# Attention with a routed expert layer on eight cores: expert weight loads spread over the attention stage, expert outputs gated early and added in DRAM by indirect DMA

**Profile.** One profiled execution on the slowest core, in us unless ns is written; L12 is line 12 of the kernel. 1 busy time (PEld: TensorE's weight loads), 2 busy tenths in 40 slices (PEclk: granted clock), 3 DMA queues, 4 the chain that ended last, 5 costly groups with the idle time before them and its releaser, 6 DMA issues.

```text
span 1399.0 us, 21928 instructions; the slowest of 8 cores (1390.5 to 1399.0 us)
## 1 busy us (share of the span) xinstructions
PE 981.9 (70%) x5701; PEld 378.5 (27%) x5784; DVE 727.3 (52%) x1018; ACT 608.2 (43%) x740; POOL 551.2 (39%) x576
## 2 busy tenths in 40 slices
PE   0379999999692008888888988888888884144553
PEld 0134444444340002233223232222322321011211
DVE  0266676587541007886656665666666562124332
ACT  0444464455330006775655655655555552211211
POOL 2044554556882203333324242242422324624344
PEclk9989999999896557999999999999999997578677
DMA  9934354276469894143426243252422615944333
GB/s 192 219 110 144 115 167 152 92 197 135 90 92 173 167 192 102 48 105 102 113 74 165 70 129 99 72 156 69 137 89 81 140 52 163 329 164 120 113 115 103
DMA packets 131374, 179.90 MB, mean 129 GB/s; under 512 B 65976, under 2 KB 86584, under 8 KB 128960
## 3 DMA queue, kind: packets, MB, share of 16 engines
q1 hardware_dynamic: 116784, 126.28, 31.7%
q0 software_dynamic: 14480, 52.22, 17.5%
HBM read 145.30 MB, written 58.36 MB: 146 GB/s over the span
## 4 chain that ended last, share of the span: by engine, by line
PE 45%; issue 10%; DMA 10%; DVE 10%; ACT 9%; POOL 7%; SPq 6%; another core or an unknown queue 2%; ACTq 0%; DVEq 0%; POOLq 0%
PE pbt L725 12%; PE p L564 8%; ACT s_sb L905 7%; PE p L677 7%; PE p L698 6%; PE p L607 5%; SPq L439 4%; DMA s_sb<-zsp 4%; DVE s_sb L1179 4%; PE p L817 3%; DMA s_sb<-vsp 3%; DMA s_gb_bc<-gb 2%; DVE s_we L1015 2%; POOL s_sb L1406 1%
## 5 line engine op out<-in xcount | busy, mean ns | idle before, releaser
L905 ACT ACTIVATE s_sb<-p 128x1024 bf16<-128x1024 f32 (+3 forms) x418 | 365.3, 926 | 253.7 <-PE p L677 250.1
L1406 POOL TENSOR_TENSOR s_sb<-s_sb,s_masks 128x256 bf16<-128x256 bf16 x256 | 172.2, 694 | 438.3 <-ACT s_sb L905 305.6
L1179 DVE CAST s_sb<-p 128x1024 bf16<-128x1024 f32 (+3 forms) x222 | 220.3, 993 | 174.4 <-PE p L677 171.7
L677 PE MATMUL p<-s_sb 64*128 64x512 bf16 (+3 forms) x1280 | 205.1, 359 | 147.4 <-DMA s_sb<-vsp 94.1
L698 PE MATMUL p<-s_sb 128*64 128x512 bf16 (+3 forms) x1280 | 191.5, 368 | 18.1 <-POOL s_sb L1406 11.3
L725 PE MATMUL pbt<-s_we,s_sb 128*128 x584 | 183.0, 380 | 18.5 <-issue 12.3
L564 PE MATMUL p<-s_we 128*128 128x512 bf16 x747 | 178.7, 392 | 9.6 <-DVE s_sb L1039 7.2
L817 PE MATMUL p<-s_sb 128*128 128x512 bf16 x250 | 82.7, 499 | 123.2 <-DMA s_sb<-zsp 118.1
L1183 DVE TENSOR_TENSOR s_sb<-s_sb 128x1024 bf16<-128x1024 bf16 (+3 forms) x222 | 146.2, 659 | 23.5 <-DVE s_sb L1179 0.5
L677 PEld LDWEIGHTS p<-s_sb 64*128 64x128 bf16 x1280 | 57.4, 94 | 278.7 <-issue 270.6
L607 PE MATMUL p<-s_we 128*128 128x512 bf16 x496 | 120.4, 398 | 9.0 <-DVE s_we L1015 7.7
(11 more groups left out here) (107 smaller groups left out, 874.8 us busy)
## 6 DMA issues: line engine op xcount, KB each, us to landing
yrows<-s_sb SPq DMA_DIRECT2D x78, 256.0 KB, 2.1
s_we<-x SPq DMA_DIRECT2D x32, 512.0 KB, 7.0
s_we<-we POOLq DMA_DIRECT2D x8, 2048.0 KB, 24.9
s_we<-rope SPq DMA_DIRECT2D x8, 1024.0 KB, 6.7
ksp<-s_sb SPq DMA_DIRECT2D x32, 256.0 KB
vsp<-s_sb SPq DMA_DIRECT2D x32, 256.0 KB
s_sb<-ksp SPq DMA_DIRECT2D x8, 1024.0 KB
s_sb<-vsp SPq DMA_DIRECT2D x8, 1024.0 KB
```

Of the source, the lines that this page charges most:

```text
L677: mm = E.matmul(ptri[i % 3][:, u * 512 + off:(u + 1) * 512], kTw[w % 2][64 * u:64 * u + 64, kb * 128:(kb + 1) * 128], qT[n % 4][64 * u:64 ...
L905: E.activation(both_heads(pat[i % 6], off), both_heads(ptri[i % 3][:, :], off), AF.Square).then_inc(s_act, 1)
L1179: E.tensor_copy(P, both_heads(ptri[i % 3][:, :], off)).then_inc(s_cpy, 1)
L1406: E.tensor_tensor(B, B, masks[:, mask * 128:(mask + 1) * 128] .rearrange("p q -> p () q").broadcast_to([128, 2, 128]), ALU.mult).then_inc( ...
```

**Old kernel.**

| what | value |
|---|---|
| time, median of three runs | 1407.29 us (1401.22 to 1407.72) |
| the profiled execution | 1400.84 us; span of its slowest core 1399.0 us |
| projection stage, until TensorE goes idle | about 430 us |
| TensorE idle before the first attention step | 94.1 us |
| attention and expert chunks | about 522 to 1172 us |
| closing loop, with what leads into it | about 1172 to 1399 us |
| TensorE, VectorE, ScalarE, GpSimd busy | 70%, 52%, 43%, 39% |
| granted TensorE clock by stretch: 70-450, 450-480, 480-560, 560-1150, 1150-1399 us | 0.92, 0.50, 0.60, 0.99 to 1.00, 0.67 to 0.76 |
| busy share of the DMA engines, 450-480 and 700-900 us | 0.95 at 178 GB/s, 0.36 at 102 GB/s |
| busiest fortieth of the span | 329 GB/s |
| median from issue to landing | expert weights 24.9 us, gather of 128 rows 4.0, store of an H chunk 2.1, gather of expert rows 21.7, z of a block 5.1 |

**Reference program.**

```python
xn = layernorm(x)                                  # x: (4, 4096, 1024) f32
q, k, v = (split(xn @ W.T + b) for W, b in ...)    # 16 heads of 64
q, k = rope(rmsnorm(q)), rope(rmsnorm(k))
scores = einsum('bqhd,bkhd->bhqk', q, k)
pattern = square(scores / 64) * causal             # no softmax
z = einsum('bhqk,bkhd->bqhd', pattern, v)
s = xn + z @ Wo.T
logits = xn @ gate_w.T + gate_b                    # 8 experts, the top 2 are kept
gate = softmax(where(top2, logits, -inf))
y = sum over e of gate[e] * (xn @ expert_w[e] + expert_b[e])
out = x + s * silu(y)
```

**Modification.** The chunks now run from group 84 to 290. Seven of the eight expert loads move from the end of the projection stage to attention groups 4, 14, ... 64. Each slot of the routing table holds a token and its gate; padding slots point to extra rows. The evacuation of an H chunk multiplies by the gate, and an indirect DMA on GpSimd's queue adds the 128 rows to their tokens' sums in DRAM, which ScalarE's queue has set to zero during the projections. The sums (half the bytes of the earlier gathers) are read by plain loads on SyncE's queue from six groups after the last chunk on. In the closing loop the load of z no longer stands behind the final sum of an earlier block, the output is stored from another buffer, and VectorE does one addition where it did two gated ones.

```diff
-CH_FROM, CH_TO = 60, 316
...
+CH_FROM, CH_TO = 84, 290
...
-y_d = dt("yrows", [NTILE * 128, D], F32)
...
+y_d = [dt(f"ysum{i}", [SO + 128, 512], F32) for i in range(2)]
...
+first_y = max(b for b in range(NB) if chunk_at[b]) + 6
...
+zero = f32(sb2, 27680, 1024)
...
-def store_y(E, c):
-    k, half = chunks[c][1:]
-    j = int(n_half[c]) - 1
-    E.wait_ge(s_me, c + 1)
-    E.dma_start(out=y_d[k * 128:(k + 1) * 128,
-                        half * 512:(half + 1) * 512],
-                in_=yst[j % 2]).then_inc(s_yo[j % 2], 16)
+def load_sum(E, rc):
+    for half in range(2):
+        E.dma_start(out=y1[rc][:, half * 512:(half + 1) * 512],
+                    in_=y_d[half][rc * 128:(rc + 1) * 128, :]
+                    ).then_inc(s_yg[rc // 4], 16)
+
...
-        if b >= 2:
-            for c in chunk_at[b - 2]:
-                if chunks[c][0] == "H":
-                    store_y(E, c)
+
+        if b == first_y:
+            E.wait_ge(s_mh, 2 * NTILE)
+            for i in range(2):
+                E.wait_ge(s_yo[i], 16 * NTILE)
+        if first_y <= b < first_y + RCO:
+            load_sum(E, b - first_y)
...
-    for rc in range(RCO):
-        E.dma_start(
-            out=zrc[rc % 2].rearrange("p (c r) -> p c r", c=C2),
-            in_=zsp_d[:, :, rc * 128:(rc + 1) * 128].rearrange(
-                "c p r -> p c r")).then_inc(s_zr[rc % 2], 16)
...
+    for rc in range(2):
+        load_zrc(E, rc)
+    for rc in range(3):
+        load_xc(E, rc)
+    for rc in range(RCO + 1):
+        if rc + 2 < RCO:
+            E.wait_ge(s_o, rc + 1)
+            load_zrc(E, rc + 2)
         if rc >= 1:
             m = rc - 1
             E.wait_ge(s_fin, m + 1)
             E.dma_start(out=out_d[m * 128:(m + 1) * 128, :],
-                        in_=xc[m % 3]).then_inc(s_out[m % 3], 16)
...
-        if rc + 2 < RCO:
-            E.wait_ge(s_o, rc + 1)
...
+                        in_=y2[m]).then_inc(s_out[m % 3], 16)
+            if m + 3 < RCO:
+                load_xc(E, m + 3)
...
-        if j >= 2:
-            E.wait_ge(s_yo[j % 2], 16 * (j // 2))
-        E.copy(yst[j % 2], pmo).then_inc(s_me, 1)
+        if k >= 1:
+            E.wait_ge(s_yo[half], 16 * k)
+        E.activation(yst[half], pmo, AF.Copy, scale=gate_of(k)
+                     ).then_inc(s_me, 1)
...
+        if tiles[n] == (1, "K", 0):
+            E.wait_ge(s_z0, 1)
+            for half in range(2):
+                E.dma_start(
+                    out=y_d[half][SO:SO + 128, :],
+                    in_=zero[:, 0:512]).then_inc(s_az, 16)
+            E.dma_start(out=xn_d[SO:SO + 128, :],
+                        in_=sb2[:, 27680:28704]).then_inc(s_az, 16)
+        if g in (1, 2) and kind == "K" and q in (1, 3):
+            E.dma_start(
+                out=y_d[g - 1][(q // 2) * 1024:(q // 2 + 1) * 1024, :]
+                .rearrange("(r p) d -> p r d", p=128),
+                in_=zero[:, 0:512].rearrange("p d -> p () d")
+                .broadcast_to([128, 8, 512])).then_inc(s_az, 16)
...
-        if j >= 2:
-            E.wait_ge(s_yo[j % 2], 16 * (j // 2))
-        E.tensor_copy(yst[j % 2], pmo).then_inc(s_me, 1)
+        if k >= 1:
+            E.wait_ge(s_yo[half], 16 * k)
+        E.tensor_single_scalar(yst[half], pmo, gate_of(k), ALU.mult
+                               ).then_inc(s_me, 1)
...
-        E.scalar_tensor_tensor(y1[rc], y1[rc], g12[:, rc:rc + 1],
-                               p45[:, :], ALU.mult, ALU.add
-                               ).then_inc(s_t1, 1)
-        E.wait_ge(s_t1, rc + 1)
-        E.scalar_tensor_tensor(y1[rc], y2[rc],
-                               g12[:, RCO + rc:RCO + rc + 1],
-                               y1[rc], ALU.mult, ALU.add
-                               ).then_inc(s_t2, 1)
+        E.tensor_tensor(y1[rc], y1[rc], p45[:, :], ALU.add
+                        ).then_inc(s_t2, 1)
...
+def add_rows(E, c):
+
+    k, half = chunks[c][1:]
+    E.wait_ge(s_me, c + 1)
+    E.indirect_dma_start(
+        out=y_d[half][:, :],
+        out_offset=bass.IndirectOffsetOnAxis(
+            ap=sidx[:, 2 * k:2 * k + 1], axis=0),
+        in_=yst[half], in_offset=None, compute_op=ALU.add
+    ).then_inc(s_yo[half], 16)
...
-        if tiles[n] == (NG - 2, "V", 1):
-            E.wait_ge(s_xn, RC)
-            cast_expert(E, 4)
-            cast_expert(E, 5)
-        if tiles[n] == (NG - 1, "V", 0):
-            E.wait_ge(s_pj, 2 * last_k + 2)
-            cast_expert(E, 0)
-            E.wait_ge(s_rot, 4 * NKQ)
-            cast_expert(E, 6)
-            E.wait_ge(s_add, 2 * NKQ)
-            cast_expert(E, 7)
...
-    cast_expert(E, 1)
-    cast_expert(E, 3)
+    E.wait_ge(s_rot, 4 * NKQ)
+    E.wait_ge(s_add, 2 * NKQ)
...
+    E.wait_ge(s_az, 16 * 7)
...
+    cast_at = {4 + 10 * i: e
+               for i, e in enumerate((0, 1, 3, 4, 5, 6, 7))}
...
+        if b in cast_at:
+            cast_expert(E, cast_at[b])
...
-        if b == min(group_of[NCH - 1] + 4, len(chunk_at) - 1):
-            E.wait_ge(s_mh, 2 * NTILE)
-            for i in range(2):
-                E.wait_ge(s_yo[i], 16 * NTILE)
-            for rc in range(RCO):
-                for j, to in ((rc, y1[rc]), (RCO + rc, y2[rc])):
-                    E.indirect_dma_start(
-                        out=to, out_offset=None, in_=y_d[:, :],
-                        in_offset=bass.IndirectOffsetOnAxis(
-                            ap=idx[:, j:j + 1], axis=0)
-                    ).then_inc(s_yg[rc // 4], 16)
+        for c in chunk_at[b - 2] if b >= 2 else []:
+            if chunks[c][0] == "H":
+                add_rows(E, c)
...
-        E.tensor_tensor(xc[rc % 3], y2[rc], xc[rc % 3], ALU.add
+        E.tensor_tensor(y2[rc], y2[rc], xc[rc % 3], ALU.add
```

More of the change, by code:

```diff
@@ L19 @@
 WE_BASE = 16512
-CH_FROM, CH_TO = 60, 316
-RT_DD, RT_MK, RT_GD, RT_PRE, RT_IDX, RT_END = 12, 13, 19, 21, 33, 36
+CH_FROM, CH_TO = 84, 290
+RT_DD, RT_MK, RT_GD, RT_PRE, RT_IDX, RT_END = 12, 13, 19, 21, 34, 37
 def make_cfg(S=4096, D=1024, NH=16, NE=8):
@@ L68, in build_program @@
     rt_d = dt("rtab", [128, 128], F32, kind="ExternalInput")
-    ti_d = dt("tokid", [128, RCO], U32, kind="ExternalInput")
+    ti_d = dt("tokid", [128, 4 * RCO], U32, kind="ExternalInput")
+    s0_d = dt("slots0", [NTILE * 128, 2], U32, kind="ExternalInput")
     qsp_d = dt("qsp", [C2, 128, SO], BF16)
@@ L74, in build_program @@
     zsp_d = dt("zsp", [C2, 128, SO], BF16)
-    xn_d = dt("xnrows", [SO, D], BF16)
-    slot_d = dt("slots", [NTILE * 128, 1], U32)
-    y_d = dt("yrows", [NTILE * 128, D], F32)
+    xn_d = dt("xnrows", [SO + 128, D], BF16)
+    slot_d = dt("slots", [NTILE * 128, 2], U32)
+    y_d = [dt(f"ysum{i}", [SO + 128, 512], F32) for i in range(2)]
     out_d = dt("out", [SO, D], F32, kind="ExternalOutput")
@@ L193, in build_program @@
         rtab = sbt("rtab", 128, F32)
-        tokid = sbt("tokid", RCO, U32)
+        tokid = sbt("tokid", 4 * RCO, U32)
         st_rs = sbt("st_rs", RC, F32)
@@ L211, in build_program @@
         idx = sbt("idx", 2 * RCO, U32)
-        sidx = sbt("sidx", NTILE, U32)
+        sidx = sbt("sidx", 2 * NTILE, U32)
         tex = sbt("tex", NTILE, U32)
@@ L306, in build_program @@
                              "prefix"))
-        s_zf, s_sca, s_sid = sem("slots_zero"), sem("slots"), sem("ld_slots")
+        s_zf, s_sca, s_sid = sem("slots_set"), sem("slots"), sem("ld_slots")
+        s_z0, s_az = sem("zeros"), sem("sums_zeroed")
         s_gT, s_gt = sem("gate_turned"), sem("gate_T")
@@ L326, in build_program, with gate_of @@
         s_eb, s_o = sem("bias_mm"), sem("o_mm")
-        s_t1, s_t2, s_sil, s_xr, s_s, s_pr, s_fin = (
-            sem(n) for n in ("gate_1", "gate_2", "silu", "xn_row", "s_row",
+        s_t2, s_sil, s_xr, s_s, s_pr, s_fin = (
+            sem(n) for n in ("gated_y", "silu", "xn_row", "s_row",
                              "gated", "final"))
         s_out = [sem(f"out{i}") for i in range(3)]
+        def gate_of(k):
+            return sidx[:, :].bitcast(F32)[:, 2 * k + 1:2 * k + 2]
         def both_heads(t, off):
@@ L392, in store_z, with load_zrc, load_xc @@
                         in_=zst[n % 2]).then_inc(s_zout[n % 2], 16)
-        def store_y(E, c):
-            k, half = chunks[c][1:]
-            j = int(n_half[c]) - 1
-            E.wait_ge(s_me, c + 1)
-            E.dma_start(out=y_d[k * 128:(k + 1) * 128,
-                                half * 512:(half + 1) * 512],
-                        in_=yst[j % 2]).then_inc(s_yo[j % 2], 16)
+        def load_sum(E, rc):
[3 more added lines that the diff above has]
+                            ).then_inc(s_yg[rc // 4], 16)
+        def load_zrc(E, rc):
+            E.dma_start(
+                out=zrc[rc % 2].rearrange("p (c r) -> p c r", c=C2),
+                in_=zsp_d[:, :, rc * 128:(rc + 1) * 128].rearrange(
+                    "c p r -> p c r")).then_inc(s_zr[rc % 2], 16)
+        def load_xc(E, rc):
+            E.dma_start(out=xc[rc % 3], in_=x_d[rc * 128:(rc + 1) * 128, :]
```

(53 more changed lines are left out.)

**Estimate beforehand.** Two stretches where TensorE waits, before attention and in the closing loop, bound the change; attention between them is paced by TensorE with its evacuations. 1407 - 72 - 99 + 22 = 1258 us, range 1230 to 1310.

**Effect.** Faster: a run takes 9.3% less time than it did.

The kernel after takes 1278.84 us (median of four, 1269.58 to 1299.03) where the kernel before takes 1407.51: the ratio is 0.907, with a 95% interval of 0.898 to 0.916. Ratios here compare runs in which both dies ran at the same clock; medians of some kernels include others, so the stages are read from the profiles. The profiled execution took 1286.69 us, its slowest core 1285.1; the profiled executions, before and after, are 114 us apart, the medians 128.7.

What follows compares the result with a forecast made beforehand.

Steps and rivals of the forecast that it cites:

- The gap before attention: Before attention: without seven expert loads ahead of K and V, TensorE's wait of 94.1 us falls to 22, a gain of 72.
- The closing loop: After attention: z fetched during the previous block's products; sixteen blocks at 6.5 us, 128 in place of 227, a gain of 99.
- Attention: the step that failed: In attention: denser chunks, more chunk-free groups and weight loads cost some 19 us, zeroing the sums 3; both estimates.
- a later theory of 27 us: Attention, old kernel with chunks at groups 84 to 290: 50 more chunk-free groups leave TensorE idle 27 us more.
- The strongest way to a slower kernel: Attention: DRAM additions of some 10.5 us hold up ScalarE or VectorE 4.5 us in 39 tiles; about 1430 us; slower 0.03.

**Why the prediction was right.**

The forecast was 1258 us in a range of 1230 to 1310; 1278.84 was measured. The side and the two places of the gain were right. In the stages of the profiles the gap before attention came out as forecast, the closing loop gained 31 us more than forecast and attention lost 65 us more. That the loop's error took back half of attention's was luck, and the range was wide enough for the rest.

**Main cause.** The kernel is 128.7 us faster (1407.51 to 1278.84) above all because the time from the last attention scores to the end fell from 232.5 to 102.4 us. Three pieces of that were measured. The new order of the closing loop, put alone into the old kernel, took 64.8 us off this stage and brought the whole to 0.952 of its time: z no longer waits for the final sum of an earlier block. Moving the expert loads and chunks forward as well, so that the expert gathers are issued inside attention, took another 46.2 off it (167.7 to 121.5); but 33.8 us came back inside attention, where TensorE waited while they were issued. Adding in DRAM and reading the sums by plain loads took the last 19.1 (to 102.4). The stages ahead of it net a loss: 71.2 us gained before attention, 87.4 lost in it. Over the whole span of the slowest core these three steps took 63.5, 31.1 and 19.3 us off (1399.0, 1335.5, 1304.4, 1285.1), so the order of the loop alone is more than half of the gain.

**The gap before attention: right in size.** The forecast was that, without seven weight loads in front of K and V, TensorE's wait of 94.1 us would shrink to about 22, a gain of 72. It became 18.6 us, and the first scores started 71.2 us earlier.

**The closing loop: right in mechanism, undersized.** The step was sixteen blocks of 6.5 us, 128 us in all in place of 227. A block took 4.82 us, less than the 5 to 7 that the forecast allowed, bound by GpSimd's two operations (2.35 and 2.36 us): the products, 5.15 us in the old kernel, took 3.63 on the chain late in the new loop, at a granted clock of 0.89 in this stage in place of 0.70 before (both lie between the levels of 0.50 and 1.00; TensorE was busy 70% of the stage in place of 41%). That rise of the clock was not in the forecast. From the start of the last score product to the end 130 us were gained where 99 were forecast. (A pair of blocks took 20.7 to 22.7 us in the old kernel, not 20 to 21 as the forecast read it.)

**Attention: the step that failed.** The term said that denser chunks, chunk-free groups and weight loads beside attention would cost some 19 us, and zeroing 3; the additions in DRAM stood in it at nothing. Attention took 87.4 us longer (644.7 to 732.1). It divides as follows:
- 44.4 us were given back to the moved weight loads. With the chunks of the old kernel moved to groups 84 to 290 and nothing else changed, the 84 groups ahead of the first chunk took 125.5 us; with the loads beside them, 169.9. VectorE waited 42.0 us, in two pieces, for the small rows that scale z; in the new kernel with the seven loads left out that wait was gone and the groups took 127.3. So of the 71.2 us gained before attention more than half came back as this wait. Together with the gathers inside attention this is why the moved loads with the new window, put alone into the old kernel, gained only some 30 us on cores 0 to 3 (median span 1363.8 in place of 1393.9), though they started attention about 70 us earlier, and nothing in the time of the slowest core (1411.01 us), which was late before attention.
- 34.9 us belong to the indirect additions: 21.6 from the first to the last transposing chunk, 13.3 behind it, where an addition took 19.15 us behind the load of Wo on the same queue. With plain stores in their place both went, and the kernel took 1248.77 us. The gathers that they replace are no better at this spot: with loads and loop order changed but rows still gathered, TensorE waited 33.8 us while GpSimd issued 32 gathers, and the span was 19.3 us longer than with the additions.
- 8.1 us are the window of the chunks: the old kernel with its chunks alone moved to groups 84 to 290 took 1.0056 of its time. This part the forecast's 19 us would have covered; a later theory of 27 us for it fell.

The Trainium skill's page "DMA: Bandwidth & Descriptors" (section "Queues, rings and completion order") says that each DMA engine takes packets from the queues in turn. The wait of 42.0 us that goes away with the loads, though these stand on another queue than the small rows, agrees with engines so shared.

**The strongest way to a slower kernel** was real in kind only. It held that the additions would keep their buffers too long, 4.5 us in each of 39 tiles, or 175 us. The buffers were waited for 41.6 us in all (28.0 on ScalarE, 13.6 on VectorE), in eight waits.

Left open: what part of the additions' cost is the buffers, what part GpSimd's longer issue and what part the clock, since plain stores change all three. From 640 to 1060 us TensorE waited 4.3 us for GpSimd's masks with additions and 0.5 with plain stores, at a granted clock of 0.97 and 1.00, and from 640 to 1080 us a product of the expert chunks took 390 ns and 377. Not tried: loading the rows that scale z further ahead, or Wo on another queue.

**What to carry to other kernels.**

Bulk loads moved from a gap into a busy stage are not free: look for small loads in that stage that are issued late, as the two of 128 KB for each z, which were waited for here. When a loop's load stands behind the final step of an earlier block in the same queue, reordering the queue can be tried alone, and was the largest gain here (64.8 us); look next at which engine's pair of operations then sets the pace. Work put on an engine's queue also stops whatever that engine computes in between: 32 gathers issued in attention cost 34 us through masks that were due.

**What the hardware showed that was not expected.**

GpSimd and VectorE held each other up in the closing loop: with both running on SBUF rows of 1024 f32 values, in the old kernel with the loop's new order alone VectorE's addition of two such rows went from 1.28 us to a median of 1.91 and at most 3.19, and GpSimd's from 2.35 to 3.15 (mean 2.85 over the loop). In the kernel after VectorE reads one of the two operands from PSUM, and GpSimd's stays at 2.36. The Trainium skill's page "SBUF — State Buffer" (section "SBUF: two separate sides") states that a VectorE operation with two SBUF inputs and a GpSimd operation that reads SBUF exclude each other for the whole instruction; the trace agrees within 0.2 us: an addition that started 1.38 us before GpSimd's operation ended took 1.18 us longer, and GpSimd's next operation, started 0.94 us before the addition ended, took 0.80 us longer.

An indirect addition occupies GpSimd 1.6 us for its issue where a gather takes about 1.0:

```profile
L1323 POOL DMA_INDIRECT ysum<-s_sb,s_sidx x78: 1555/1586/2061, 627.8 to 1144.0; - x78
```

That is 126 us of GpSimd over the run. A plain store in its place is issued by SyncE and takes nothing of GpSimd.
